# Second attention: values as weights in four column tiles, the result turned back by transposes, the output bias added by TensorE

## The chip, the cores and the metric

The kernel runs on one core of a Trainium2 chip. The metric is the device time of one execution in microseconds (us), the median of three runs. A core has TensorE (PE: matrix products, with weight loads listed apart as PEld), VectorE (DVE), ScalarE (ACT), GpSimd (POOL) and SyncE (SP, which issues DMAs). Each takes its own list of instructions in order and waits on semaphores that the others raise.

## What is computed

A block of two gated cross-attentions and two expert layers over 64 sequences of 128 tokens with width 128, against contexts of 77 tokens. The change touches only the second attention, which has 16 heads of width 8 and relative position tables for keys and values:

```python
def _L1_xattn_ref(query, key, value, Wq, bq, Wk, bk, Wv, bv, Wo, bo, rel_key_table, rel_value_table):
    q = (query @ Wq + bq).reshape(B, Sq, nh, hd).transpose(0, 2, 1, 3)
    k = (key @ Wk + bk).reshape(B, Sk, nh, hd).transpose(0, 2, 1, 3)
    v = (value @ Wv + bv).reshape(B, Sk, nh, hd).transpose(0, 2, 1, 3)
    scores = jnp.einsum('bhqd,bhkd->bhqk', q, k)
    rel_k = rel_key_table[ids]
    scores = scores + jnp.einsum('bhqd,qkd->bhqk', q, rel_k)
    scores = scores / jnp.sqrt(jnp.asarray(hd, scores.dtype))
    attn = jax.nn.softmax(scores, axis=-1)
    out = jnp.einsum('bhqk,bhkd->bhqd', attn, v)
    rel_v = rel_value_table[ids]
    out = out + jnp.einsum('bhqk,qkd->bhqd', attn, rel_v)
    out = out.transpose(0, 2, 1, 3).reshape(B, Sq, H)
    return out @ Wo + bo
...
x = x + jnp.tanh(g_xattn[1]) * _L1_xattn_ref(_layernorm(x, axis=-1), ctx_1024, ctx_1024, ...)
```

## The kernel before

The five stages of the block run one after another; the second attention is `relative_attention` (L1328). It works one sequence at a time. Every product in 16-bit floats is made of a high and a low part of each operand, so one product is three matmuls (`products`, L1407).

A *slot* handles one sequence's worth of every step, and `slots` (L65) writes the same slot for each n, sequences staggered over several slots: in slot n one finds scores of sequence n, the rest of the softmax of n - 1, the mix of n - 1, and the output of n - 3 and n - 4. Buffers come in pairs by the parity of n. Each engine has a `slot` function that lists its steps by hand, and this order is the order of execution: an instruction that waits holds back all behind it on its engine. No planner is involved.

The steps on the way, by engine:

- PE: `scores(n, u)` (L1476) for quarters u = 0 to 3, 20 matmuls each into one of two score banks; `turn(n, u)` (L1493), four transposes of the exponentials; `project` (L1459), the next sequences' queries, keys and values; `relative(n, u)` (L1502), probabilities times relative values; `mix(n, half)` (L1513), 16 matmuls for each half of the heads; `prep_turn`, `fin_turn` (L1530) and `fin_project` (L1537), the transposes of the input and of the result and the output projection.
- ACT: `exp` (L1619), `high_prob` (L1624, the high part of the turned probabilities), `copy_relative`, `high_parts` (L1592, high parts of keys, values and queries), `high_mixed` (L1644), `copy_xn`, `normalize`.
- DVE: `row_max` (L1772) and `subtract_max` (L1778) for each quarter, `low_prob` (L1786), `low_parts` (L1752, four instructions), `inverse_sum` (L1799) and `sum_parts` (L1806), which read the mix, `low_mixed` (L1793), `residual` (L1813), `statistics`.
- POOL: `mask_queries` (L1682), the queries spread by head, in two long instructions; `add_relative`, `divide`, `add_bias` (L1707).
- SP and ACT's queue move the queries and the relative values through memory to lay them out anew.

In the mix, one head's probabilities are the weights. They lie with the head innermost, `by_head = [t[:, :, :].rearrange("k g (c h) -> k (g c) h", h=NH) for t in prob_t[p]]` (L1520), so a head's 128 queries have a step of 16 elements. The values of the head stream through them: 8 high columns, a column of ones that gives the softmax's sum, 8 low columns and a zero. The result has queries in its partitions.

All eight PSUM banks are in use: two for scores, two for turns, one each for the preparation, relative, mix and the output (`fin_ps`).

Of the kernel before, what the change touches and what calls it, by code (L numbers as in the profile page):

```python
# [7 lines left out]
F16 = mybir.dt.float16  # L8
BF16 = mybir.dt.bfloat16
ALU = mybir.AluOpType  # L10
# [3 lines left out]
P = 128  # L14
D = 128
KC = 77
NH = 16
# [9 lines left out]
KT = KC + P - QC  # L27
QB = 2 * HD
# [1299 lines left out]
def relative_attention(nc, B, io, x_all, stats, mean, rstd, xn_shift, ident, gates, ctx_t, tables, q_dram, r_dram):  # L1328
# [6 lines left out]
    with ExitStack() as ctx:  # L1335
# [23 lines left out]
        value = [sb(f"value{p}", [KC, NH, 2 * (HD + 1)], F16) for p in range(2)]  # L1359
# [4 lines left out]
        rel_all = [sb(f"rel_all{p}", [P, QG, QC * HD]) for p in range(2)]  # L1364
        rel = [sb(f"rel{p}", [P, NH, HD]) for p in range(2)]
# [5 lines left out]
        sel, bias_rows = sb("sel", [P, P], F16), sb("bias_rows", [P, D], F16)  # L1371
        prob = [sb(f"prob{k}", [P, 4, KC]) for k in range(4)]
# [3 lines left out]
        prep_ps, rel_ps, mix_ps, fin_ps = ps("prep"), ps("rel"), ps("mix"), ps("fin")  # L1376
# [20 lines left out]
        mix_ready, rden_ready, summed = sem("mix_ready"), sem("rden_ready"), sem("summed")  # L1397
        rel_added, mixed_ready = sem("rel_added"), sem("mixed_ready")
        mixed_turned, mixed_high, mixed_low = sem("mixed_turned"), sem("mixed_high"), sem("mixed_low")
        y_ready, x_biased, x_ready = sem("y_ready"), sem("x_biased"), sem("x_ready")  # L1400
# [10 lines left out]
        with nc.Block(name="a1") as block:  # L1411
# [35 lines left out]
            def _(pe):  # L1447
# [65 lines left out]
                def mix(n, p, half):  # L1513
                    if inside(n, 0, B):
                        if half == 0:
                            pe.wait_ge(prob_low, 4 * n + 4)
                            pe.wait_ge(proj_low, n + 3)
                            wait(pe, summed, n)
                            wait(pe, rden_ready, n)
                        by_head = [t[:, :, :].rearrange("k g (c h) -> k (g c) h", h=NH) for t in prob_t[p]]  # L1520
                        for h in range(8 * half, 8 * half + 8):
                            own = mix_ps[:, 2 * (HD + 1) * h:2 * (HD + 1) * (h + 1)]
                            nc.tensor.matmul(own, by_head[0][:, :, h], value[p][:, h, :], start=True, stop=False,
                                             skip_group_check=True)
                            mm = nc.tensor.matmul(own[:, 0:HD + 1], by_head[1][:, :, h], value[p][:, h, 0:HD + 1],
                                                  start=False, stop=True, skip_group_check=True)
                        if half == 1:
                            mm.then_inc(mix_ready, 1)
# [455 lines left out]
```

## Time and profile before

| | |
|---|---|
| median of three runs | 2243.23 us (2242.27 to 2245.75) |
| the profiled execution | 2245.57 us, of which the span 2243.7 us |
| mean granted clock of PE | 0.966 of full speed |
| PE busy | 2083.9 us (93%) |
| DVE busy | 1932.0 us (86%) |
| ACT busy | 1553.9 us (69%) |
| POOL busy | 1599.4 us (71%) |

A row of a timeline gives the start in us from the span's start, the duration, the engine, the line, the operation and "out<-in"; brackets give the idle time before it and what ended it. Durations of matmuls include the way through the array, so the distance between starts, not the duration, is what a stream of them costs. The second attention lies between about 1212 and 1836 us.

### The profile page before, as it was taken

How to read it: one execution, taken by the hardware profiler on the slowest of the kernel's cores; microseconds unless marked ns; L12 is line 12 of the kernel's file. 1: busy time of each engine (PE TensorE's matmuls, PEld its weight loads, DVE VectorE, ACT ScalarE, POOL GpSimd, SP SyncE). 2: the span in 40 equal slices, each digit the busy share in tenths (PEclk: the TensorE clock that was granted, in tenths of full speed). 3: DMA queues.
4: the chain of work that ended last, by engine and by line, in shares of the span. 5: the costliest groups of instructions: out<-in, count | busy, mean ns of one | idle time of the engine just before them, and what ended most of it. 6: DMA issues, size and time to landing. Idle time of an engine off the chain costs nothing. (4 is left out here: it accounts for less than half of the span.)

```text
span 2243.7 us, 82073 instructions
## 1 busy us (share of the span) xinstructions
PE 2083.9 (93%) x28022; PEld 1634.7 (73%) x28022; DVE 1932.0 (86%) x4355; ACT 1553.9 (69%) x3446; POOL 1599.4 (71%) x1521
## 2 busy tenths in 40 slices
PE   3999999975999999999995999999999964999999
PEld 2788888843666666666664999999999962666666
DVE  5899999986888888888885888888888878888888
ACT  3788888863555555555563777777777755888887
POOL 1577777632666666666665999999999942888887
PEclk9999999976999999999997999999999987999999
DMA  5000000003322232222321455555455430000000
GB/s 156 9 6 6 6 6 6 7 1 78 99 89 79 83 89 76 86 84 78 89 65 36 78 80 80 80 78 77 77 77 77 78 71 1 11 14 14 9 14 14
DMA packets 476586, 121.39 MB, mean 54 GB/s; under 512 B 432023, under 2 KB 446999, under 8 KB 475748
## 3 DMA queue, kind: packets, MB, share of 16 engines
q1 hardware_dynamic: 344132, 86.86, 18.3%
q10 hardware_dynamic: 132384, 33.63, 6.6%
q8 instruction: 41, 0.67, 0.1%
q14 instruction: 29, 0.24, 0.0%
HBM read 106.51 MB, written 13.89 MB: 54 GB/s over the span
## 5 line engine op out<-in xcount | busy, mean ns | idle before, releaser
L1164 POOL TENSOR_TENSOR f_low<-f_hidden,f_high 128x512 f16<-128x512 f32 x336 | 442.4, 1322 | 217.7 <-ACT f_high L1096 215.9
L1122 DVE TENSOR_TENSOR f_hidden<-f_hidden,f_share 128x512 f32<-128x512 f32 x336 | 374.6, 1115 | 0.0
L1311 POOL TENSOR_TENSOR f_low<-f_hidden,f_high 128x512 f16<-128x512 f32 x256 | 296.9, 1161 | 82.9 <-ACT f_high L1254 82.6
L1102 ACT ACTIVATE f_act_out<-f_gate 128x512 f32<-128x512 f32 x336 | 200.6, 597 | 192.5 <-PE f_gate L1066 192.5
L1145 DVE SCALAR_TENSOR_TENSOR f_hidden<-f_up,f_act_out 128x512 f32<-128x512 f32 x336 | 229.8, 684 | 82.8 <-PE f_up L1066 50.9
L1687 POOL TENSOR_TENSOR a_q_head_high<-a_q_t_high,a_head_mask 128x2048 f16<-128x2048 f16 x64 | 233.0, 3641 | 55.7 <-PE a_score L1489 47.5
L1096 ACT ACTIVATE f_high<-f_hidden 128x512 f16<-128x512 f32 x336 | 210.8, 627 | 73.0 <-DVE f_hidden L1122 71.6
L1076 PE MATMUL f_y<-w_high,f_high 128*128 128x128 f16 x1344 | 243.4, 220 | 2.0 <-POOL f_low L1164 2.0
L1076 PE MATMUL f_y<-w_low,f_high 128*128 128x128 f16 x1344 | 243.4, 220 | 0.0
L1076 PE MATMUL f_y<-w_high,f_low 128*128 128x128 f16 x1344 | 243.4, 220 | 0.0
L1687 POOL TENSOR_TENSOR a_q_head_low<-a_q_t_low,a_head_mask 128x2048 f16<-128x2048 f16 x64 | 232.9, 3639 | 0.0
L1297 DVE SCALAR_TENSOR_TENSOR f_hidden<-f_in,f_act_out 128x512 f32<-128x512 f32 x256 | 175.9, 687 | 50.0 <-ACT f_act_out L1261 50.0
L1629 ACT ACTIVATE a_prob_t_high<-a_trans 77x512 f16<-77x512 f32 x256 | 152.0, 594 | 93.9 <-PE a_trans L1498 88.8
L1261 ACT ACTIVATE f_act_out<-f_in 128x512 f32<-128x512 f32 x256 | 153.0, 598 | 75.9 <-PE f_in L1223 70.3
L1790 DVE TENSOR_TENSOR a_prob_t_low<-a_trans,a_prob_t_high 77x512 f16<-77x512 f32 x256 | 175.1, 684 | 17.7 <-ACT a_prob_t_high L1629 5.8
L1487 PE MATMUL a_score<-a_k_t_high,a_q_head_high 128*128 128x77 f16 x1024 | 186.3, 201 | 2.8 <-POOL a_q_head_low L1687 2.8
L1235 PE MATMUL f_y<-w_high,f_high 128*128 128x128 f16 x1024 | 184.8, 219 | 2.2 <-DVE x_all L1275 0.6
L1489 PE MATMUL a_score<-table_low,a_q_pos 128*128 128x77 f16 x1024 | 186.7, 202 | 0.0
L1489 PE MATMUL a_score<-table_high,a_q_pos 128*128 128x77 f16 x1024 | 186.6, 201 | 0.0
L1487 PE MATMUL a_score<-a_k_t_high,a_q_head_low 128*128 128x77 f16 x1024 | 186.4, 201 | 0.0
L1487 PE MATMUL a_score<-a_k_t_low,a_q_head_high 128*128 128x77 f16 x1024 | 186.2, 201 | 0.0
L1235 PE MATMUL f_y<-w_high,f_low 128*128 128x128 f16 x1024 | 184.6, 219 | 0.0
(263 smaller groups left out, 8525.2 us busy)
## 6 DMA issues: line engine op xcount, KB each, us to landing
f_share<-expert_shares SPq DMA_DIRECT2D x128, 256.0 KB, 3.2
a_q_pos<-queries ACTq DMA_DIRECT2D x64, 512.0 KB, 3.9
f_share<-expert_shares SPq DMA_DIRECT2D x128, 128.0 KB, 3.0
relative_values<-a_rel_all SPq DMA_DIRECT2D x512, 8.0 KB, 1.7
x_all<-in_x SPq DMA_DIRECT2D x4, 1024.0 KB, 8.1
f_share<-expert_shares SPq DMA_DIRECT2D x128, 32.0 KB, 1.8
queries<-a_q_parts SPq DMA_DIRECT2D x64, 64.0 KB, 4.1
a_rel<-relative_values SPq DMA_DIRECT2D x64, 64.0 KB, 3.3
```

Of the source, the lines that this page charges most:

```text
L1076: mm = nc.tensor.matmul(dst, h[r][:, own], w_down[part][:, m, :], start=(m == 0 and t == 0 and k == 0), stop=(m == M - 1 and k == 2), skip ...
L1096: nc.scalar.activation(high[r][:, :], hidden[r][:, :], ACT.Copy).then_inc(high_ready, 1)
L1102: nc.scalar.activation(act_out[m % RING][:, :], gate_ps[m % BANKS][:, :], ACT.Silu, scale=1.0 / WSCALE).then_inc(act_ready, 1)
L1122: nc.vector.tensor_tensor(hidden[r][:, :], hidden[r][:, :], share[k][:, :, :].rearrange("p t q -> p (t q)"), ALU.mult).then_inc(scaled, 1)
L1145: nc.vector.scalar_tensor_tensor(out=hidden[r][:, :], in0=up_ps[m % BANKS][:, :], scalar=1.0 / WSCALE, in1=act_out[r][:, :], op0=ALU.mult, ...
L1164: nc.gpsimd.tensor_tensor(low[r][:, :], hidden[r][:, :], high[r][:, :], ALU.subtract).then_inc(low_ready, 1)
L1235: mm = nc.tensor.matmul(dst, h[m % RING][:, own], w_down[part][:, m, :], start=(c == 0 and t == 0 and k == 0), stop=(c == per - 1 and k == 2),
L1297: nc.vector.scalar_tensor_tensor(out=dst, in0=src, scalar=scalar, in1=a, op0=op, op1=ALU.mult).then_inc(hidden_ready, 1)
L1311: nc.gpsimd.tensor_tensor(low[k][:, :], hidden[k][:, :], high[k][:, :], ALU.subtract).then_inc(low_ready, 1)
L1487: nc.tensor.matmul(dst, q[:, QC * g:QC * (g + 1), :], t[:, :], start=(k == 0), stop=False)
L1489: mm = nc.tensor.matmul(dst, q_pos[p][:, g, :], key_table[k][:, 0, window], start=False, stop=(k == 1))
L1687: nc.gpsimd.tensor_tensor(q_head[p][k][:, :, :], q_t[p][k][:, :].unsqueeze(2).broadcast_to([P, P, NH]), head_mask[:, :].unsqueeze(1).broad ...
```

## The change

The diff swaps the roles in the mix. Values become the weights, 32 columns for a head (`VW`), and a head's probabilities are streamed. Four heads write to four strips of 32 partitions of a new bank `rows_ps`, each strip a column tile of PE's array. The result has head and width in its partitions, so ACT copies the bank to `mixed_rows` (`copy_rows`), and four transposes on PE (`mix_turn`) turn it back into `mix_ps`, where `inverse_sum` and `sum_parts` read it. The bank for the output, `fin_ps`, is now the same as `mix_ps`, and waits are added for that.

The output bias is split into a high and a low row, `out_rows`, and PE adds it with one more matmul in `fin_project`; POOL's `add_bias` goes. The slots of PE, ACT, DVE and POOL are reordered, and the last steps of a sequence (`fin_project`, `high_mixed`, `low_mixed`, `residual`, `statistics`) run for n - 3 where some ran for n - 4.

```diff
+QUARTERS, VW = 4, P // 4
...
-        value = [sb(f"value{p}", [KC, NH, 2 * (HD + 1)], F16) for p in range(2)]
+        value = [sb(f"value{p}", [KC, NH, VW], F16) for p in range(2)]
...
+        mixed_rows = sb("mixed_rows", [P, QUARTERS, P])
...
+        out_rows = sb("out_rows", [P, D], F16)
...
-        prep_ps, rel_ps, mix_ps, fin_ps = ps("prep"), ps("rel"), ps("mix"), ps("fin")
+        prep_ps, rel_ps, rows_ps, mix_ps = ps("prep"), ps("rel"), ps("rows"), ps("mix")
+        fin_ps = mix_ps
...
-                def mix(n, p, half):
-                    if inside(n, 0, B):
-                        if half == 0:
-                            pe.wait_ge(prob_low, 4 * n + 4)
-                            pe.wait_ge(proj_low, n + 3)
-                            wait(pe, summed, n)
-                            wait(pe, rden_ready, n)
+                def mix(n, p):
+                    if inside(n, 0, B):
+                        pe.wait_ge(prob_low, 4 * n + 4)
+                        pe.wait_ge(proj_low, n + 3)
+                        wait(pe, rows_copied, n)
                         by_head = [t[:, :, :].rearrange("k g (c h) -> k (g c) h", h=NH) for t in prob_t[p]]
-                        for h in range(8 * half, 8 * half + 8):
-                            own = mix_ps[:, 2 * (HD + 1) * h:2 * (HD + 1) * (h + 1)]
-                            nc.tensor.matmul(own, by_head[0][:, :, h], value[p][:, h, :], start=True, stop=False,
-                                             skip_group_check=True)
-                            mm = nc.tensor.matmul(own[:, 0:HD + 1], by_head[1][:, :, h], value[p][:, h, 0:HD + 1],
-                                                  start=False, stop=True, skip_group_check=True)
-                        if half == 1:
-                            mm.then_inc(mix_ready, 1)
+                        for u in range(QUARTERS):
+                            own = [rows_ps[VW * j:VW * (j + 1), P * u:P * (u + 1)] for j in range(4)]
+                            for j in range(4):
+                                nc.tensor.matmul(own[j], value[p][:, 4 * u + j, :], by_head[0][:, :, 4 * u + j],
+                                                 start=True, stop=False, skip_group_check=True)
+                            for j in range(4):
+                                mm = nc.tensor.matmul(own[j][0:HD + 1, :], value[p][:, 4 * u + j, 0:HD + 1],
+                                                      by_head[1][:, :, 4 * u + j], start=False, stop=True,
+                                                      skip_group_check=True)
+                        mm.then_inc(mix_ready, 1)
+
+                def mix_turn(n):
+                    if inside(n, 0, B):
+                        pe.wait_ge(rows_copied, n + 1)
+                        wait(pe, x_ready, n - 1)
+                        for u in range(QUARTERS):
+                            mm = nc.tensor.transpose(mix_ps[:, P * u:P * (u + 1)], mixed_rows[:, u, :], ident[:, :])
+                        mm.then_inc(rows_turned, 1)
 
                 def fin_turn(n, p):
                     if inside(n, 0, B):
                         pe.wait_ge(mixed_ready, n + 1)
+                        pe.wait_ge(summed, min(n + 2, B) if isinstance(n, int) else n + 2)
+                        pe.wait_ge(rden_ready, min(n + 2, B) if isinstance(n, int) else n + 2)
                         wait(pe, x_ready, n)
                         nc.tensor.transpose(fin_ps[:, 0:P], mixed[p][:, :, :].rearrange("q h d -> q (h d)"),
                                             ident[:, :]).then_inc(mixed_turned, 1)
...
                 def fin_project(n, p):
                     if inside(n, 0, B):
                         pe.wait_ge(mixed_low, n + 1)
+                        if isinstance(n, int) and n == 0:
+                            pe.wait_ge(out_bias, 4)
                         for k, (m, w) in enumerate(products(mixed_t[p], w_out)):
-                            mm = nc.tensor.matmul(fin_ps[:, 0:D], m[:, :], w[:, :], start=(k == 0), stop=(k == 2))
+                            nc.tensor.matmul(fin_ps[:, 0:D], m[:, :], w[:, :], start=(k == 0), stop=False)
+                        mm = nc.tensor.matmul(fin_ps[:, 0:D], sel[:, :], out_rows[:, :], start=False, stop=True)
                         mm.then_inc(y_ready, 1)
...
                     scores(n, p, 0)
                     turn(n - 1, 2)
                     project(n, p)
+                    mix_turn(n - 2)
                     relative(n - 1, o, 0)
                     scores(n, p, 1)
                     turn(n - 1, 3)
                     relative(n - 1, o, 1)
-                    fin_project(n - 4, p)
+                    fin_turn(n - 3, o)
                     scores(n, p, 2)
                     turn(n, 0)
                     relative(n - 1, o, 2)
-                    mix(n - 1, o, 0)
+                    fin_project(n - 3, o)
                     prep_turn(n + 3, o)
                     scores(n, p, 3)
                     turn(n, 1)
                     relative(n - 1, o, 3)
-                    mix(n - 1, o, 1)
-                    fin_turn(n - 3, o)
+                    mix(n - 1, o)
...
+                def copy_rows(n):
+                    if inside(n, 0, B):
+                        act.wait_ge(mix_ready, n + 1)
+                        wait(act, rows_turned, n)
+                        nc.scalar.activation(mixed_rows[:, :, :].rearrange("r u q -> r (u q)"), rows_ps[:, :],
+                                             ACT.Copy).then_inc(rows_copied, 1)
...
                 def slot(n, p):
                     o = 1 - p
                     high_prob(n - 1, o, 2)
+                    copy_rows(n - 2)
                     high_parts(n, p)
                     copy_relative(n - 1, o, 0)
                     exp(n, 0)
                     copy_relative(n - 1, o, 1)
                     exp(n, 1)
                     high_prob(n, p, 0)
+                    high_mixed(n - 3, o)
                     copy_relative(n - 1, o, 2)
                     exp(n, 2)
                     copy_xn(n + 3, o)
                     high_prob(n, p, 1)
                     copy_relative(n - 1, o, 3)
                     exp(n, 3)
-                    high_mixed(n - 3, o)
                     normalize(n + 4, p)
...
                 for p in range(2):
-                    for k in range(2):
-                        own = (HD + 1) * k + HD
-                        nc.gpsimd.memset(value[p][:, :, own:own + 1], 1.0 - k)
+                    nc.gpsimd.memset(value[p][:, :, HD:HD + 1], 1.0)
+                    nc.gpsimd.memset(value[p][:, :, 2 * HD + 1:VW], 0.0)
                     last = nc.gpsimd.memset(q_pos[p][:, :, :], 0.0)
                 last.then_inc(cleared, 1)
...
-                def add_bias(n):
-                    if inside(n, 0, B):
-                        pool.wait_ge(xn_ready, n + 1)
-                        nc.gpsimd.tensor_tensor(x_all[:, n, :], x_all[:, n, :], b_o[:, :], ALU.add).then_inc(x_biased, 1)
-
                 def slot(n, p):
                     o = 1 - p
+                    add_relative(n - 3, o)
+                    divide(n - 3, o)
                     mask_queries(n + 1, o)
-                    add_relative(n - 3, o)
-                    add_bias(n)
-                    divide(n - 3, o)
...
+                dve.wait_ge(weights_ready, 3)
+                nc.vector.tensor_copy(out_rows[:, :], b_o[:, :]).then_inc(out_bias, 1)
+                dve.wait_ge(out_bias, 1)
+                nc.vector.tensor_tensor(b_o[:, :], b_o[:, :], out_rows[:, :], ALU.subtract).then_inc(out_bias, 1)
+                dve.wait_ge(out_bias, 2)
+                nc.vector.tensor_scalar(b_o[:, :], b_o[:, :], ident[:, 1:2], None, ALU.mult).then_inc(out_bias, 1)
+                dve.wait_ge(out_bias, 3)
+                nc.vector.scalar_tensor_tensor(out=out_rows[:, :], in0=out_rows[:, :], scalar=ident[:, 0:1], in1=b_o[:, :],
+                                               op0=ALU.mult, op1=ALU.add).then_inc(out_bias, 1)
...
                 def inverse_sum(n, p):
                     if inside(n, 0, B):
-                        m = mix_ps[:, 0:2 * NH * (HD + 1)].rearrange("q (h d) -> q h d", h=NH)
-                        dve.wait_ge(mix_ready, n + 1)
+                        m = mix_ps[:, :].rearrange("q (h w) -> q h w", h=NH)
+                        dve.wait_ge(rows_turned, n + 1)
                         wait(dve, mixed_ready, n - 1)
                         nc.vector.reciprocal(rden[p][:, :], m[:, :, HD]).then_inc(rden_ready, 1)
 
                 def sum_parts(n, p):
                     if inside(n, 0, B):
-                        m = mix_ps[:, 0:2 * NH * (HD + 1)].rearrange("q (h a d) -> q h d a", h=NH, a=2)
-                        dve.wait_ge(mix_ready, n + 1)
+                        m = mix_ps[:, :].rearrange("q (h w) -> q h w", h=NH)[:, :, 0:2 * (HD + 1)]
+                        m = m.rearrange("q h (a d) -> q h d a", a=2)
+                        dve.wait_ge(rows_turned, n + 1)
                         wait(dve, mixed_turned, n - 1)
                         nc.vector.tensor_reduce(mixed[p][:, :, :], m[:, :, 0:HD, :], AX_X, ALU.add).then_inc(summed, 1)
 
                 def residual(n):
                     if inside(n, 0, B):
                         dve.wait_ge(y_ready, n + 1)
-                        dve.wait_ge(x_biased, n + 1)
                         nc.vector.tensor_tensor(x_all[:, n, :], x_all[:, n, :], fin_ps[:, 0:D],
                                                 ALU.add).then_inc(x_ready, 1)
...
                 def slot(n, p):
                     o = 1 - p
                     row_max(n, 0)
-                    low_mixed(n - 4, p)
                     subtract_max(n, 0)
                     low_prob(n - 1, o, 2)
+                    row_max(n, 1)
+                    subtract_max(n, 1)
                     inverse_sum(n - 2, p)
-                    row_max(n, 1)
+                    low_parts(n, p)
                     sum_parts(n - 2, p)
-                    subtract_max(n, 1)
                     low_prob(n - 1, o, 3)
-                    residual(n - 4)
-                    low_parts(n, p)
                     row_max(n, 2)
-                    statistics(n - 4)
                     subtract_max(n, 2)
+                    low_mixed(n - 3, o)
                     low_prob(n, p, 0)
+                    low_xn(n + 3, o)
                     row_max(n, 3)
-                    low_xn(n + 3, o)
                     subtract_max(n, 3)
+                    residual(n - 3)
                     low_prob(n, p, 1)
+                    statistics(n - 3)
```

In slot n, PE's `mix_turn` handles sequence n - 2, so it follows ACT's `copy_rows(n - 2)`; `fin_turn(n - 3)` additionally waits until `inverse_sum` and `sum_parts` of n - 2 are through. Not shown are the declarations of the new semaphores.

## Rows read from the trace of the kernel before

**Rows 1.** Busy time by stretch: length, then PE, PEld, DVE, ACT, POOL busy, clock, DMA

```profile
1500.00:1600.00 100.00, 100.00 (x2096) 98.60 (x2093) 87.69 (x239) 73.26 (x205) 91.28 (x55) 1.00 0.51 79
```

**Rows 2.** Timeline of POOL, the first of its long instructions, two slots apart

```profile
1504.67 3.64 POOL L1687 TENSOR_TENSOR a_q_head_high<-a_q_t_high,a_head_mask 128x2048 f16<-128x2048 f16 x1 [0.76 <-PE a_score L1489]
...
1523.17 3.64 POOL L1687 TENSOR_TENSOR a_q_head_high<-a_q_t_high,a_head_mask 128x2048 f16<-128x2048 f16 x1 [0.76 <-PE a_score L1489]
```

**Rows 3.** Timeline of PE, the first instruction of seven successive steps

```profile
1505.25 0.21 PE L1523 MATMUL a_mix<-a_value,a_prob_t_high 77*128 77x18 f16 x1
...
1506.26 0.31 PE L1534 MATMUL a_fin<-ident,a_mixed 128*128 128x128 f32 x1
1506.40 0.20 PE L1487 MATMUL a_score<-a_k_t_high,a_q_head_high 128*128 128x77 f16 x1
...
1507.10 0.64 PE L1498 MATMUL a_trans<-ident,a_prob 128*77 128x128 f32 x4
1507.57 0.20 PE L1456 MATMUL a_prep<-ctx_t_high,table_high 128*128 x1
...
1508.24 0.19 PE L1509 MATMUL a_rel<-table_high,a_prob_t_high 77*128 77x64 f16 x1
...
1508.59 0.20 PE L1487 MATMUL a_score<-a_k_t_high,a_q_head_high 128*128 128x77 f16 x1
```

**Rows 4.** Timeline of ACT in the same slot

```profile
1507.92 0.59 ACT L1629 ACTIVATE a_prob_t_high<-a_trans 77x512 f16<-77x512 f32 x1 [0.58 <-PE a_trans L1498]
1508.52 0.33 ACT L1598 ACTIVATE a_k_t_high<-a_prep,a_b_k 128x77 f16<-128x77 f32 x1
```

**Rows 5.** Timeline of DVE in the same slot

```profile
1507.30 0.48 DVE L1776 TENSOR_REDUCE a_top<-a_score 128x4 f32<-128x308 f32 x1 [0.76 <-PE a_score L1489]
...
1509.16 0.24 DVE L1804 RECIPROCAL a_rden<-a_mix 128x16 f32<-128x16 f32 x1
...
1509.89 0.41 DVE L1811 TENSOR_REDUCE a_mixed<-a_mix 128x128 f32<-128x256 f32 x1
...
1511.53 0.28 DVE L1757 TENSOR_TENSOR a_q_parts<-a_prep,a_q_parts 128x128 f16<-128x128 f32 x1
...
1512.39 0.47 DVE L1776 TENSOR_REDUCE a_top<-a_score 128x4 f32<-128x308 f32 x1
...
1512.98 0.48 DVE L1783 TENSOR_TENSOR a_prob<-a_score,a_top 128x308 f32<-128x308 f32 x1
1513.37 0.68 DVE L1790 TENSOR_TENSOR a_prob_t_low<-a_trans,a_prob_t_high 77x512 f16<-77x512 f32 x1
```

**Rows 6.** Timeline at the stage's end, where the output steps stand alone

```profile
1825.97 0.28 ACT L1648 ACTIVATE a_mixed_t_high<-a_fin 128x128 f16<-128x128 f32 x1 [0.88 <-PE a_fin L1534]
1826.28 0.29 DVE L1796 TENSOR_TENSOR a_mixed_t_low<-a_fin,a_mixed_t_high 128x128 f16<-128x128 f32 x1 [2.70 <-ACT a_mixed_t_high L1648]
...
1826.63 0.29 PE L1541 MATMUL a_fin<-a_w_out_high,a_mixed_t_high 128*128 128x128 f16 x1 [0.70 <-DVE a_mixed_t_low L1796]
```

**Rows 7.** Groups by line, 1325 to 2000 us: count, busy us, mean ns, idle before

```profile
L1523 PEld LDWEIGHTS a_mix<-a_value,a_prob_t_high 77*128 77x128 f16 x880 | 111.4, 164 | 0.0
...
L1509 PEld LDWEIGHTS a_rel<-table_high,a_prob_t_high 77*128 77x128 f16 x876 | 80.4, 97 | 5.8 <-issue 2.0
...
L840 ACT ACTIVATE r_xt<-r_turn_ps 128x512 f32<-128x512 f32 x16 | 10.0, 624 | 7.3 <-PE r_turn_ps L799 7.3
```

**Rows 8.** Timeline of PE in the two routers: matmuls in column tiles

```profile
478.90 1.08 PE L807 MATMUL r_rows_ps<-r_xt,r_w_rows 128*64 128x512 f32 x4
...
1846.54 1.06 PE L807 MATMUL r_rows_ps<-r_xt,r_w_rows 128*32 128x512 f32 x8 [0.28 <-ACT r_xt L840]
```

**Rows 9.** Busy time by stretch in the last router, columns as in rows 1

```profile
1845.00:1851.70 6.70, 4.31 (x30) 2.26 (x29) 6.04 (x17) 6.63 (x16) 5.86 (x7) 1.00 0.35 148
1851.70:1858.50 6.80, 3.58 (x26) 1.83 (x24) 6.51 (x23) 5.25 (x16) 2.76 (x4) 1.00 0.00 0
1858.50:1865.40 6.90, 5.65 (x24) 3.37 (x25) 6.65 (x23) 4.84 (x15) 0.77 (x1) 0.51 0.01 2
```

More of the change, by code:

```diff
@@ L1396, in relative_attention @@
         rel_ready, rel_copied = sem("rel_ready"), sem("rel_copied")
-        mix_ready, rden_ready, summed = sem("mix_ready"), sem("rden_ready"), sem("summed")
+        mix_ready, rows_copied, rows_turned = sem("mix_ready"), sem("rows_copied"), sem("rows_turned")
+        rden_ready, summed = sem("rden_ready"), sem("summed")
         rel_added, mixed_ready = sem("rel_added"), sem("mixed_ready")
         mixed_turned, mixed_high, mixed_low = sem("mixed_turned"), sem("mixed_high"), sem("mixed_low")
-        y_ready, x_biased, x_ready = sem("y_ready"), sem("x_biased"), sem("x_ready")
+        y_ready, x_ready, out_bias = sem("y_ready"), sem("x_ready"), sem("out_bias")
         SCALE = float(HD) ** -0.5
```

## Prediction

> **What bounds the kernel now.** I read in this order: busy time by stretch, one slot on each engine, then who waits for whom. By stretch, TensorE (PE) is busy for the whole of 100 us in the second attention at granted clock 1.00, while VectorE (DVE) has 87.69, ScalarE (ACT) 73.26 and GpSimd (POOL) 91.28 [rows 1]. POOL repeats every 9.25 us (1504.67 to 1523.17 is two slots) and waits 0.76 us in each for PE's scores [rows 2]: it follows PE. So a slot, one sequence of 128 queries, lasts as long as PE's list: 64 of them make the stage. One slot of PE read by start times [rows 3]: one quarter of scores 0.70 us (1506.40 to 1507.10), one turn 0.47, the projection 0.67 for 13 matmuls, one quarter of relative 0.35, the transpose fin_turn 0.14, and half of the mix 1.01 (1505.25 to 1506.26). Four quarters each of scores, turn and relative, two halves of mix, the projection, two small transposes and fin_project give 9.2: no gap. The reader should see that the idle times stand on the other side: ACT waits 0.58 us for a turn [rows 4], DVE 0.76 us for scores [rows 5], POOL 0.76, each for PE. PE waits for nobody because most of what it takes up (the exponentials of quarters 2 and 3, the probabilities, the result for the output) was begun a slot earlier.
>
> **The mix itself.** 32 matmuls in 2.02 us, 0.063 apart, with only 18 or 9 columns to stream; relative's twelve take 0.029 each with 64 columns. What is long is the weight load: 164 ns for probabilities taken with a step of 16 elements, 97 ns for relative's, which lie side by side [rows 7]. The change makes values the weights (short, side by side) and streams the stepped probabilities, 128 columns, in four column tiles. So 2.02 us go. What comes is eight rounds of four matmuls. That column tiles run side by side is seen in the routers: four passes in two tiles of 64 columns take 1.08 us, eight passes in four tiles of 32 columns take 1.06 [rows 8]. One round without penalty costs 0.67/13 = 0.052, so eight cost 0.42: the lower end. No row shows a stepped operand being streamed. If each of the 32 streams takes what the same elements take as weights and the tiles don't help, the cost is 32 x 0.063 = 2.02: the upper end. The step stretched the weight path 0.063/0.029 = 2.2 times; I take this factor, 8 x 0.052 x 2.2 = 0.92, and 0.13 for changing into and out of tiles, which no row shows, estimated as two hand-overs of 0.06 [rows 6]: 1.05 us. It is nearer the low end because the tiles' overlap has a row and their loss has none.
>
> The Trainium skill (SBUF — State Buffer, Specifications) says that accesses need at least two hits on a 16-byte line for full bandwidth; a step of 16 two-byte elements gives one. The longer weight load agrees, and by the rule alone the stream is slowed too, by an amount that the page doesn't give.
>
> **PE's other work.** Four transposes (mix_turn) are added, as many as in a turn: 0.47. One bias matmul: 0.05. PE's work per slot is then 9.25 - 2.02 + 0.47 + 0.05 + 1.05 = 8.80. Alone that would be a gain of 0.45 us a slot.
>
> **The waits that the new order adds.** Three steps now hand their result to another engine and want it back within the same slot, and PE takes its list in order, so all behind a wait waits too. I count from the start of a slot's first scores.
>
> First, mix_turn(n-2) waits for copy_rows(n-2) on ACT, which stands behind high_prob(n-1,2), which waits for turn(n-1,2) of this same slot. The turn starts at 0.70; high_prob starts 0.82 after it (1507.10 to 1507.92) and ACT's next 0.60 later [rows 3, 4]; a copy of 128x512 from PSUM takes 0.62 [rows 7]; 0.06 to reach PE, as from DVE's end 1826.57 to 1826.63 [rows 6]. mix_turn can start at 2.80. PE comes out of the projection at 1.84. Wait: 0.96 us. Behind it stand relative, scores(n,1) and so DVE, ACT and POOL.
>
> Second, fin_turn(n-3) now shares the bank of mix_ps and waits for sum_parts(n-2). On DVE sum_parts comes after row_max(n,1), subtract_max(n,1), inverse_sum and low_parts(n), so it waits for scores(n,1) of this slot. From the start of scores(n,1): 0.90 to the row maximum (1506.40 to 1507.30), 0.48 plus 0.03 for it, 0.39 to the next after a subtraction (1512.98 to 1513.37), reciprocal 0.24, the four low parts 0.86 (1511.53 to 1512.39), sum 0.41, and 0.06 to PE: 3.37 [rows 3, 5, 6]. PE has only scores, turn and relative in between: 1.52. Wait: 1.85 us. Behind it: scores(n,2).
>
> Third, fin_project(n-3) waits for low_mixed (DVE), after high_mixed (ACT), which stands behind high_prob(n,0), which waits for turn(n,0) just before on PE. From the turn's start: 0.82 + 0.60 to the start of high_mixed, 0.31 from its start to that of low_mixed, 0.35 from there to PE [rows 3, 4, 6]: 2.08. PE has turn and relative: 0.82. Wait: 1.26 us. DVE is no later: its subtraction of quarter 2 is over 0.5 us before. Behind it: prep_turn, scores(n,3), mix.
>
> These add, since they follow one another on one engine: 4.07 us. Pipelining on DVE and ACT could take 0.1 to 0.3 off the sum; queues busier than I see add as much. A gain is excluded: the waits are between instructions of the same slot, and no earlier start of either end is possible.
>
> **What costs nothing.** POOL loses add_bias, about 0.4 us, but already waits for PE, and its mask of 2 x 3.64 [rows 2] fits easily in a longer slot. If that cover were gone it would be the bound at about 8 us. ACT gains 0.62 on 73% of a slot. DVE's work is the same, with four maxima directly ahead of their subtractions. Both have room in the longer slot. SP's queues keep their order and get more time. The four DVE instructions that split the output bias run once, about 1.2 us at most. The value tile's pad is cleared once. residual loses its wait for POOL. The last projections come a slot earlier, but the stage's end hangs on the relative values' way through memory: I put it at nothing, give or take 5 us in all.
>
> **Sum.** 8.80 + 4.07 = 12.87 us a slot against 9.25: 3.62 more. The first two slots lack the steps, so 62 slots: 224 us. The profiled execution took 2245.57 (span 2243.7, 1.9 around it): 2470. It stands 0.1% above the median of 2243.23, so the median comes to 2467. With the mix at 0.42 a slot is 12.24 and the time 2428; at 2.02, 13.84 and 2528.
>
> **Rivals.**
>
> The gain arrives: PE stays the bound and the waits hide. The Trainium skill (TensorEngine Tiling (Array Packing), Performance Considerations) advises just this swap of stationary and streaming with 4x column tiling for a small right side, and warns in the same section that PSUM evacuation isn't sped up. In rows: PE's 7.75 + 0.42 = 8.17 us a slot, 1.08 less, 67 us: 2176. It decides if the copy, the sum and the low part are ready when PE comes, that is if ACT is done by 1.84 us rather than 2.80. For it: the tiles do overlap [rows 8]. Against it: all three chains begin with an instruction of the same slot. 4%.
>
> The tiles don't do what they should: stepped streams take turns. Then the mix costs 2.02 as before, transposes and bias come on top, and the waits stand: 2528. For it: the step's price on loads [rows 7]. 12%.
>
> The clock falls. With 8.8 us of work in 12.9, PE is busy 68% of a slot, and the waits lie close together in its middle. In the last router the granted clock stayed 1.00 after a stretch with PE busy 4.31 of 6.70 us and was 0.51 after one with 3.58 of 6.80 [rows 9]: 64% and 53%. [...] If an eighth to a quarter of PE's work ran at 1.2 GHz, 1.1 to 2.2 us a slot come on top: 2535 to 2605. 20%.
>
> One chain is shorter than read, or partly hidden: 2 us a slot instead of 3.6, 2370. 6%, a sixth of it with so much hidden that nothing is left.
>
> **How the numbers follow.** The three waits at full clock: 58%, by themselves 2425 to 2500. With the others: slower 0.95, the gain 0.04, and 0.01 for within 0.2%, about what a measurement of this kernel can tell from no change. The range 2410 to 2565 takes in the forecast's own, the stepped streams and the milder half of the clock case, and leaves out the gain, the short chain and the worse half of the clock: about 0.8.
>
> **What would show it.** In the changed kernel's profile: PE busy well under 100% in this stage, near 75% by records, which include each matmul's way through the array; a wait of mix's transposes for ACT's copy near 1.0 us in each slot, of fin_turn for DVE's sum near 1.9, of fin_project for DVE's low part near 1.3; scores every 12.9 us; the mix block near 1 us from its first start to the next scores. I'm wrong if PE's idle rows name none of these three, if the mix block is far from 1 us, or if the clock in this stage is under 1.00.

## The result, and the profile after

The changed kernel takes 2516.3 us (2514.39 to 2518.81) against 2244.0 before (2242.27 to 2245.75): 1.1214 times as long, 95% interval 1.1195 to 1.1234. The forecast was 2467, its range 2410 to 2565. Line numbers in rows are those of the kernel that the row is from.

Busy time by stretch in the second attention, the columns of [rows 1]:

```profile
1300.00:1400.00 100.00, 75.93 (x1468) 64.41 (x1465) 63.06 (x159) 53.15 (x149) 60.68 (x30) 1.00 0.34 52
1500.00:1600.00 100.00, 77.04 (x1465) 64.69 (x1462) 63.30 (x161) 52.13 (x146) 59.24 (x29) 0.98 0.33 51
```

In [rows 1] PE was busy for all of the stretch; now it has 77.04 of 100 us, at almost the same granted clock, and every other engine has fallen with it: DVE from 87.69 to 63.30, ACT from 73.26 to 52.13, POOL from 91.28 to 59.24. No engine is full. That is the picture of a list that waits for round trips, not of a new bound. Who waits for whom on PE, 1300 to 2000 us (total us, times, longest):

```profile
PE a_mix L1549 <- DVE a_mixed L1840: 86.2, 51, 1.7
PE a_mix L1558 <- DVE a_mixed_t_low L1824: 48.5, 51, 1.0
PE a_mix L1540 <- ACT a_mixed_rows L1666: 35.4, 52, 0.7
```

These are the three waits of the prediction, once a slot each, and there are no others. One slot on PE, the timeline's rows with a wait and the mix block:

```profile
1602.87 0.65 PE L1540 MATMUL a_mix<-ident,a_mixed_rows 128*128 128x128 f32 x4 [0.73 <-ACT a_mixed_rows L1666]
...
1607.08 0.30 PE L1549 MATMUL a_mix<-ident,a_mixed 128*128 128x128 f32 x1 [1.69 <-DVE a_mixed L1840]
...
1609.86 0.23 PE L1558 MATMUL a_mix<-a_w_out_high,a_mixed_t_high 128*128 128x128 f16 x1 [0.96 <-DVE a_mixed_t_low L1824]
...
1611.83 0.40 PE L1527 MATMUL a_rows<-a_prob_t_high,a_value 77*32 77x128 f16 x4
1612.04 0.42 PE L1530 MATMUL a_rows<-a_prob_t_low,a_value 77*9 77x128 f16 x4
1612.27 0.42 PE L1527 MATMUL a_rows<-a_prob_t_high,a_value 77*32 77x128 f16 x4
...
1613.44 0.42 PE L1530 MATMUL a_rows<-a_prob_t_low,a_value 77*9 77x128 f16 x4
...
1616.44 0.66 PE L1540 MATMUL a_mix<-ident,a_mixed_rows 128*128 128x128 f32 x4 [0.63 <-ACT a_mixed_rows L1666]
```

The idle time in brackets begins when the last product has left the array. What the list loses is 0.16 more: from start to start the projection takes 1.56 where its work is 0.67, the two quarters of relative ahead of fin_turn and fin_project 2.21 and 1.47 where theirs is 0.35. The waits are 0.89, 1.85 and 1.12, together 3.86 us; in every second slot the first is 0.80 (the 0.63 in brackets of the last row), so that the mean is 3.82. The mix block's eight rounds start 0.23 apart, and the block runs from 1611.83 to the next scores at 1613.79: 1.96, with 0.09 more at its entry (relative ahead of it takes 0.44 instead of 0.35). The slot from one mix_turn to the next is 1616.44 - 1602.87 = 13.57 us and ends in the shorter first wait: 9.80 of work and 3.77 of waits. With the longer one it is 13.67, in the mean 13.62.

### The profile page after: what moved, and what is told of

Its sections match the earlier page's. It is cut to its first block and busy times, and to the rows that moved or that the text cites. A ratio compares the mean times of both kernels' runs of the same rounds, so it can differ in the third digit from the quotient of the medians.

```text
span 2517.0 us, 82668 instructions
## 1 busy us (share of the span) xinstructions
PE 2155.1 (86%) x28342; PEld 1611.8 (64%) x28342; DVE 1966.6 (78%) x4359; ACT 1580.4 (63%) x3510; POOL 1578.1 (63%) x1457
## 5 line engine op out<-in xcount | busy, mean ns | idle before, releaser
L1804 DVE TENSOR_REDUCE a_top<-a_score 128x4 f32<-128x308 f32 x256 | 122.5, 479 | 236.8 <-PE a_score L1494 231.1
L1077 PE MATMUL f_y<-w_high,f_low 128*128 128x128 f16 x1344 | 242.4, 219 | 0.0
```

What stands on the lines that cost most here:

```text
L1077: mm = nc.tensor.matmul(dst, h[r][:, own], w_down[part][:, m, :], start=(m == 0 and t == 0 and k == 0), stop=(m == M - 1 and k == 2), skip ...
```

## The experiments

Unless said otherwise each is an edit of the changed kernel, and saving means against 2516.3 us. A slot is the distance of one step's starts in the timeline. The first six experiments were timed once each; kernels that were timed more often spread over 2 to 9 us, less than any saving read here.

**Probabilities side by side.** Only the moving operand of the mix is changed: for each head it takes 128 elements that lie next to each other, so that other rows of the probabilities are mixed.

```diff
-  nc.tensor.matmul(own[j], value[p][:, 4 * u + j, :], by_head[0][:, :, 4 * u + j],
+  nc.tensor.matmul(own[j], value[p][:, 4 * u + j, :], prob_t[p][0][:, 4 * u + j, :],
...
```

> The changed kernel, but the mix streams 128 probabilities that lie side by side (one query group's 128 rows, prob_t[p][:, g, :]) in place of one head's with a step of 16 elements; same shapes, same four tiles, so the result of the mix is that of other rows. The mix took 1.96 us a slot (eight rounds of about 0.22). Theory A, the step makes the streams slow: eight rounds of 0.052 to 0.06, a mix of 0.45 to 0.6 us, 1.4 us less in each of 62 slots, about 2430 us. Theory B, column tiles with 128 streamed columns don't overlap: the mix stays near 1.9 and the time near 2516.

Measured 2456.9 us. Timeline of the mix block, first two rounds and the last:

```profile
1612.82 0.24 PE L1526 MATMUL a_rows<-a_prob_t_high,a_value 77*32 77x128 f16 x4
1612.89 0.23 PE L1529 MATMUL a_rows<-a_prob_t_low,a_value 77*9 77x128 f16 x4
...
1613.22 0.23 PE L1529 MATMUL a_rows<-a_prob_t_low,a_value 77*9 77x128 f16 x4
```

Rounds are 0.056 apart instead of 0.23, the block takes 0.56 us instead of 1.96. So the step of 16 elements is what the block costs: a round takes 4.1 times as long. Of 62 x 1.40 = 87 us only 59 came back. The three waits are as long as before, and a fourth is new, ahead of the scores behind the mix in every second slot (total us, times, longest, 1300 to 2000 us):

```profile
PE a_score L1492 <- issue: 6.0, 24, 0.3
```

From start to start it costs 0.3 us every second time, some 10 us in the stage; what ends it the profile doesn't show. Most of the rest goes with the clock:

```profile
1300.00:1400.00 100.00, 74.52 (x1503) 69.03 (x1499) 66.18 (x170) 54.05 (x151) 58.11 (x31) 0.91 0.37 57
1500.00:1600.00 100.00, 72.41 (x1618) 67.33 (x1614) 70.05 (x178) 57.42 (x161) 65.20 (x33) 1.00 0.38 58
```

A mean clock of 0.91 is 18 us of the 100 at 1.2 GHz. Added over the seven stretches from 1300 to 2000 it is 54 us; the changed kernel has 4. The forecast's third rival, a falling clock, is met by the experiment and not by the change. Less work with the same waits isn't enough for it: the second kernel of the next part has both, and its granted clock is 1.00 in six of these stretches and 0.98 in one.

**One strip instead of four.** Four heads that follow each other use the same 32 partitions, so their streams share one column tile; first with the step, then side by side.

```diff
-  own = [rows_ps[VW * j:VW * (j + 1), P * u:P * (u + 1)] for j in range(4)]
+  own = [rows_ps[VW * u:VW * (u + 1), P * j:P * (j + 1)] for j in range(4)]
...
```

> The changed kernel, stepped streams as there, but four heads in a row go to the same strip of the array (the same column tile), so no two neighbours can overlap; result unchanged. Theory A1, each stepped stream is slow by itself (about 0.21 us for 128 columns) and the four tiles do overlap: 32 x 0.21 = 6.7 us a mix, 4.8 us more a slot, about 2810 us. Theory A2, a stepped stream alone runs at 0.052 to 0.06 and four at once only share that rate: 32 x 0.06 = 1.9 us, no change, about 2516. Between them (0.11 each): 3.5 us, about 2610.

> Both edits: side-by-side probabilities (so again the mix of other rows) and one strip at a time. It is the control: one tile, no step, 32 x 0.052 to 0.06 = 1.7 to 1.9 us a mix by every theory, about 2505 to 2516 us. Against the first run it gives what four tiles are worth; against the second what the step costs one stream.

Measured 2784.24 and 2478.92 us. Streams that follow each other in one tile, first with the step, then (another kernel's timeline) side by side:

```profile
1604.21 0.39 PE L1527 MATMUL a_rows<-a_prob_t_high,a_value 77*32 77x128 f16 x1
1604.42 0.41 PE L1529 MATMUL a_rows<-a_prob_t_low,a_value 77*9 77x128 f16 x1
1604.65 0.41 PE L1527 MATMUL a_rows<-a_prob_t_high,a_value 77*32 77x128 f16 x1
```

```profile
1611.50 0.23 PE L1526 MATMUL a_rows<-a_prob_t_high,a_value 77*32 77x128 f16 x1
1611.56 0.22 PE L1528 MATMUL a_rows<-a_prob_t_low,a_value 77*9 77x128 f16 x1
1611.62 0.22 PE L1526 MATMUL a_rows<-a_prob_t_high,a_value 77*32 77x128 f16 x1
```

One stepped stream alone takes 0.23 us, and so do four in four tiles; one side by side takes 0.056, and so do four. The tiles overlap fully, with the step or without. The rival "stepped streams take turns" therefore falls, though its number was near: 2528 was forecast from a block of 2.02 us, and the block is that long since each stream is slow by itself. The blocks in one strip, 4.68 and 1.32 us, are shorter than the 32 streams that both expectations counted, since a strip's last streams run beside the next strip's first. So the second kernel came out below its 2505, and that the first lies near its 2810 is luck: its block is 2.72 us longer than in the changed kernel, 62 x 2.72 = 169 us, and the time 268. The rest goes with the clock, here over one block and behind it, in the columns of [rows 1]:

```profile
1604.20:1608.80 4.60, 4.60 (x35) 2.22 (x32) 1.36 (x4) 1.49 (x4) 4.60 (x2) 1.00 0.16 11
1609.00:1612.00 3.00, 3.00 (x34) 2.93 (x34) 0.95 (x2) 0.52 (x2) 1.77 (x1) 0.50 0.12 25
```

By the records PE was busy for the whole block, with stepped streams one at a time, and the clock behind it was 1.2 GHz all the same.

**Each wait by itself.** Three moves in the lists, one at a time: on DVE, inverse_sum and sum_parts ahead of row_max(n, 1); on ACT high_mixed ahead of high_prob(n, 0) and on DVE low_mixed ahead of row_max(n, 2); on ACT copy_rows ahead of high_prob(n - 1, 2).

```diff
+                    inverse_sum(n - 2, p)
+                    sum_parts(n - 2, p)
                     row_max(n, 1)
                     subtract_max(n, 1)
-                    inverse_sum(n - 2, p)
                     low_parts(n, p)
-                    sum_parts(n - 2, p)
```

> The changed kernel with inverse_sum and sum_parts ahead of row_max(n,1), subtract_max(n,1) and low_parts on DVE. If the wait of fin_turn for sum_parts (1.85 us a slot) is one of three that add up, it goes, the other two stay at 0.9 and 1.1, the slot falls from 13.6 to 11.75 and the time by 62 x 1.85 = 115 us to about 2400. If the waits overlap or DVE is late anyway, the other waits grow and the time stays within 30 us of 2516.

> The changed kernel with high_mixed ahead of high_prob(n,0) on ACT and low_mixed ahead of row_max(n,2) on DVE. If fin_project's wait for low_mixed (1.12 us a slot) stands by itself, it goes and the time falls by 62 x 1.12 = 69 us to about 2447. If it hides behind another, 2500 or more.

> The changed kernel with copy_rows ahead of high_prob(n-1,2) on ACT. If mix_turn's wait for the copy (0.89 us a slot) stands by itself, it goes and the time falls by 62 x 0.89 = 55 us to about 2461. If it hides behind another, 2500 or more.

Measured 2424.34, 2450.36 and 2475.64 us. What PE waits for, 1300 to 2000 us, in this order, one fence for each:

```profile
PE a_mix L1558 <- DVE a_mixed_t_low L1824: 75.5, 58, 1.3
PE a_mix L1540 <- ACT a_mixed_rows L1666: 40.1, 58, 1.2
```

```profile
PE a_mix L1549 <- DVE a_mixed L1840: 94.6, 56, 1.7
PE a_mix L1540 <- ACT a_mixed_rows L1666: 37.0, 55, 0.7
```

```profile
PE a_mix L1549 <- DVE a_mixed L1840: 89.6, 53, 1.7
PE a_mix L1558 <- DVE a_mixed_t_low L1824: 48.5, 54, 1.0
```

Each move takes exactly its own row away. The savings are 92, 66 and 41 us; 62 slots times the waits would be 115, 69 and 55. In the first the third wait grows from 0.96 to 1.33 a slot (75.5/58 = 1.30 in the mean), 62 x 0.37 = 23 us, and 115 - 23 = 92. The second is whole. In the third the clock takes a part back, though PE does the same work with one wait less: its mean over three of the stretches from 1300 to 2000 is 0.93, 0.91 and 0.93, and over all seven 66 us are at 1.2 GHz.

**All three moves.**

> The three moves together. If the waits add up and nothing else is late, PE is the bound again with 13.59 - 3.86 = 9.73 us a slot against 9.22 before: 62 x 0.5 = 32 us slower than before, about 2276 us. If DVE, with its four maxima directly ahead of their subtractions, or ACT is late next, a wait remains and the time lies 30 us or more above that.

Measured 2309.64 us (2307.67 to 2310.14), 1.0293 times the kernel before, 1.0276 to 1.031. Busy time by stretch, and PE's remaining wait:

```profile
1500.00:1600.00 100.00, 96.94 (x1949) 83.62 (x1946) 80.51 (x213) 72.39 (x195) 79.84 (x38) 1.00 0.46 69
```

```profile
PE a_mix L1558 <- DVE a_mixed_t_low L1824: 19.9, 57, 0.7
```

PE is all but full at full clock, the slot is 10.26 us. This is the expectation's second branch: a wait remains, and the time lies 34 us above 2276. The waits could give 62 x 3.82 = 237 us; 207 came, and the 0.50 that is left at fin_project (0.34 in brackets) is 31. So three moves of a line or two each undo most of the loss. What remains against before, about 1.0 us a slot, is half this wait and half PE's work: 9.76 against 9.25.

**The bias alone.** The kernel before, with only the output bias as a fourth matmul and POOL's add_bias taken out.

```diff
...
-  mm = nc.tensor.matmul(fin_ps[:, 0:D], m[:, :], w[:, :], start=(k == 0), stop=(k == 2))
+  nc.tensor.matmul(fin_ps[:, 0:D], m[:, :], w[:, :], start=(k == 0), stop=False)
+  mm = nc.tensor.matmul(fin_ps[:, 0:D], sel[:, :], out_rows[:, :], start=False, stop=True)
...
```

> The kernel before with one part of the change alone: the output bias added by a fourth matmul in fin_project, POOL's add_bias gone. Theory (POOL follows PE, PE is the bound): one more matmul of 0.05 us in 64 slots, 3.2 us more: 2246.5 against 2243.4, and POOL's wait for scores grows from 0.76 to about 1.2 us a slot. Rival (add_bias on POOL holds somebody up, or slows VectorE while both run): the time falls, 2235 or less.

Measured 1.0018 times the kernel before, 1.0009 to 1.0027, which is 2 to 6 us. Timeline, the bias matmul behind the third product, and POOL's mask:

```profile
1501.76 0.22 PE L1544 MATMUL a_fin<-a_w_out_high,a_mixed_t_low 128*128 128x128 f16 x1
1501.81 0.22 PE L1545 MATMUL a_fin<-a_out_rows,a_sel 128*128 128x128 f16 x1
...
1514.80 3.64 POOL L1691 TENSOR_TENSOR a_q_head_high<-a_q_t_high,a_head_mask 128x2048 f16<-128x2048 f16 x1 [1.19 <-PE a_score L1490]
```

The work taken from POOL turned into waiting (0.76 in [rows 2], 1.19 here) and the matmul of 0.05 us into time. This part of the change is a small loss in any case, because POOL follows PE.

**Runs of eight.** If a stream is slow because its elements lie alone, it need not lie side by side as a whole. With a permuted identity the turn itself puts eight elements of a head, 16 bytes, next to each other; the three moves are kept.

```diff
+  nc.vector.tensor_copy(by_head_ident[:, :].rearrange("r (h c) -> r h c", h=NH),
+                        ident[:, :].rearrange("r (c h) -> r h c", h=NH))
...
-  by_head = [t[:, :, :].rearrange("k g (c h) -> k (g c) h", h=NH) for t in prob_t[p]]
+  by_head = [t[:, :, :].rearrange("k g (h c) -> k h g c", h=NH) for t in prob_t[p]]
...
-  sp.dma_start(r_written[p][c], rel_all[p][NH * c:NH * (c + 1), :, HD * c:HD * (c + 1)]
+  sp.dma_start(r_written[p][c], rel_all[p][c:P:QC, :, HD * c:HD * (c + 1)]
```

> The changed kernel with the three moves, and in the turns an identity with its columns permuted, so that a query group's probabilities lie by head: one head's stream then has runs of 8 elements that lie side by side (16 bytes) instead of single elements with a step of 16. Theory A (a stream is slow because every element is fetched alone; runs of 16 bytes are enough): the mix block falls from 1.96 to about 0.56 us, PE's work from 9.73 to 8.33 us a slot, the slot from 10.26 to about 9.0, since VectorE's own list of 8.3 us is then nearly as long: 2309.6 - 62 x 1.26 = 2231 us. Theory B (any stream with a step pays, whatever its runs): block 1.96 and 2310 us as without the permuted turn.

> The kernel with runs of 8, and low_mixed one place earlier on VectorE, ahead of low_prob of quarter 3. Theory A with PE the bound: the last wait, 0.50 us at fin_project, goes, 62 x 0.5 = 31 us less than without this move, at most down to PE's work of 8.33 us a slot: about 2200. Rival (VectorE's list is the bound by then): no more than 5 us less. With theory B for the stream: 2280.

Measured 2274.74 us (1.0139 times before, 1.0124 to 1.0155) and, with low_mixed one place earlier, 2275.98. The mix of the first:

```profile
1544.17 0.24 PE L1528 MATMUL a_rows<-a_prob_t_high,a_value 77*32 77x128 f16 x4
1544.23 0.23 PE L1531 MATMUL a_rows<-a_prob_t_low,a_value 77*9 77x128 f16 x4
1544.29 0.23 PE L1528 MATMUL a_rows<-a_prob_t_high,a_value 77*32 77x128 f16 x4
```

Rounds are 0.057 apart, as side by side: runs of 16 bytes stream at the full rate, as theory A had it, and PE's work is about 8.4 us a slot, 0.9 less than before. But the slot is 9.60 in the mean and not 9.0, and PE has a new wait, here from 1300 to 1700 us, and POOL's only wait beside it:

```profile
PE a_score L1493 <- POOL a_q_head_low L1713: 25.4, 32, 1.2
```

```profile
POOL a_mixed L1722 <- DMA a_rel<-relative_values: 60.4, 41, 2.0
```

SP's timeline in the kernel before, then SP's and POOL's in the one with runs:

```profile
1506.12 3.76 SPq L1431 DMA_DIRECT2D relative_values<-a_rel_all  x8
1511.13 0.34 SPq L1437 DMA_DIRECT2D a_rel<-relative_values  x1
```

```profile
1603.57 5.42 SPq L1437 DMA_DIRECT2D relative_values<-a_rel_all  x8
...
1604.60 0.46 POOL L1722 TENSOR_TENSOR a_mixed<-a_mixed,a_rel 128x128 f32<-128x128 f32 x1 [1.75 <-DMA a_rel<-relative_values]
...
1612.08 0.34 SPq L1443 DMA_DIRECT2D a_rel<-relative_values  x1
...
1613.88 0.46 POOL L1722 TENSOR_TENSOR a_mixed<-a_mixed,a_rel 128x128 f32<-128x128 f32 x1 [1.15 <-DMA a_rel<-relative_values]
```

The same eight writes now take their rows from partitions eight apart. From the first write's issue to the read's it is 8.51 us instead of 5.01 (5.01 also with the three moves alone): 1.66 in the issuing, the rest in landing, where the queries' read (issued at 1607.30) runs at the same time; the two aren't told apart. POOL waits for the values, 60.4/41 = 1.47 us a slot in the mean, masks behind them, and the next scores wait for the mask. Its list is 1613.88 - 1604.60 - 1.15 = 8.13 us, and with the mean wait that is the whole slot of 9.60. With the three moves alone POOL already waited 1.09 for the values, but then 0.99 for PE's scores; in the shorter slot this room is gone. In the second kernel low_mixed came earlier and the time stayed, as its rival said. PE's waits there:

```profile
PE a_score L1493 <- POOL a_q_head_low L1713: 21.1, 26, 1.4
PE a_score L1493 <- DVE a_prob L1814: 17.7, 16, 1.2
```

The wait for low_mixed, 14.3 us in the first kernel, is gone, and that for VectorE's subtraction has grown from 3.1 to 17.7. So the rival's reason, VectorE's list, has rows too; which of the two holds the slot isn't told apart.

**Two tries to free POOL.** On the second of these kernels: the two masks around add_relative and divide, which handle a sequence one slot earlier. On the first: the same without going earlier, SP's list reordered (the read behind the first write, the queries' write last) and statistics moved.

```diff
-                    add_relative(n - 3, o)
-                    divide(n - 3, o)
-                    mask_queries(n + 1, o)
+                    mask_queries(n + 1, o, 0)
+                    add_relative(n - 2, p)
+                    divide(n - 2, p)
+                    mask_queries(n + 1, o, 1)
...
```

> The kernel with runs of 8 and four moves, and on POOL the two masks taken apart: the high half of mask_queries(n + 1), then add_relative and divide of n - 2 (the step that before came as n - 3 in the next slot), then the low half. Theory (POOL's list now sets the slot: it waits 1.2 to 1.8 us for the relative values' way through memory, then adds, divides and masks for 8.15 us, and the next scores wait for the mask): the relative values arrive under the first half, POOL waits only for scores, and the slot falls from 9.59 us to between PE's list of 8.3 and 8.9: about 8.8, so 2276 - 62 x 0.8 = 2226 us. Rival (VectorE's list of 8.3 us with its waits sets the slot as much): 9.3 us a slot and 2258.

> The kernel with runs of 8 and the three moves, with what its trace shows late taken off: the eight writes of the relative values take 5.4 us of SP's queue and 3.1 us more to land there (3.75 and 1.25 without the permuted turn), so the values come back 19 us after the last relative product, adding and masking on POOL included, and the next scores but one wait for that: 9.6 us a slot, half of it. Here SP issues the read of the sequence before behind the first of the eight writes, so that the landing lies under the next slot, and the queries' write goes last; POOL adds and divides n - 3 between the two masks instead of ahead of both; statistics goes to n - 4, behind sum_parts. Theory (that loop sets the slot): POOL waits under 0.2 us for the relative values, and the slot falls from 9.60 to what VectorE's list takes, 8.9 to 9.1: 2274.7 - 62 x 0.6 = 2237 us, within 2230 to 2243. Rival (the loop is not the bound, VectorE and TensorE hold each other up): 9.4 or more a slot, 2262 or more.

Measured 2494.81 and 2582.12 us: neither theory, nor what either rival gave as its reason. POOL's timeline of the first, ACT's of the second:

```profile
1631.45 0.45 POOL L1722 TENSOR_TENSOR a_mixed<-a_mixed,a_rel 128x128 f32<-128x128 f32 x1 [8.66 <-DMA a_rel<-relative_values]
```

```profile
1610.48 0.37 ACTq L1604 DMA_DIRECT2D a_q_pos<-queries  x1
1610.97 0.38 ACT L1661 ACTIVATE a_rel_all<-a_rel 128x256 f32<-128x256 f32 x1 [3.81 <-DMA queries<-a_q_parts]
```

In the first, the values of n - 2 are not back yet, and POOL stands 8.66 us in every second slot. In the second, the queries' write left SP behind the writes (1607.26), and ACT, which issues the read of these queries in its list, stood 3.81 us for its landing with copies and exponentials behind it. PE's longest wait there, 1300 to 1900 us, is the one for ACT:

```profile
PE a_rel L1516 <- ACT a_rel_all L1661: 150.5, 41, 4.7
```

The granted clock falls in both, to 0.83 to 0.86 and 0.81 to 0.86 in the stretches from 1300 to 2000. I had counted what a move does for the step that is moved, and not who waits for what it was moved past. That PE waits for POOL in the kernels with runs is in their rows; that the values' way through memory is the whole reason, and what the slot would be without it, stays open. The order of the kernel before on POOL, both masks ahead of add_relative, was not run with the runs. No version here is faster than the kernel before.

## Why the prediction was right, and where its sum was off

- **The bound and the mechanism**: right. PE's list was full before; afterwards it has exactly the three named waits, and each of them goes with its own move.
- **The waits**: 0.96, 1.85 and 1.26 forecast; 0.89 and 0.80 in turn, 1.85 and 1.12 found. The sum of 4.07 against 3.82 in the mean is inside the 0.1 to 0.3 allowed for pipelining. No chain was hidden or much shorter than read.
- **PE's other work**: right. mix_turn takes 0.49 with its hand-over against 0.47; the bias has its 0.05, and alone it costs 2 to 6 us.
- **The mix itself**: the term that was mis-sized, and by the prediction's own sign, a mix block far from 1 us, the part that was wrong. It was put at 8 x 0.052 x 2.2 + 0.13 = 1.05 us and is 2.05, of which 1.96 is the block. The overlap of the tiles was right, the hand-over is 0.09 where 0.13 was allowed. The step that failed is the factor 2.2, taken from how far apart matmuls start behind stepped weight loads (the loads themselves, 164 against 97 ns in [rows 7], are 1.7 times as long) and carried over to streams: streamed, the same step costs 4.1. The upper end, 2.02, was the better value, for another reason than the one given for it. The Trainium skill (SBUF — State Buffer, Specifications) wants two hits on a 16-byte line for full bandwidth; single elements 32 bytes apart and runs of 16 bytes fall on the two sides of that, and the rows agree with 0.23 against 0.056 us.
- **The sum**: 12.87 forecast, 13.57 and 13.67 in turn found, 13.62 in the mean. The mix gives +1.00 and the waits -0.25: 0.75, or 46 of the 49 us between 2467 and 2516. About 2 more are two slots of 14.7 us in which the granted clock fell to 1.2 GHz for a part (hence the 0.98 above). The two errors have opposite signs: with the waits as forecast the time would lie 15 us further off.
- **The rivals**: the clock held in the changed kernel but for those two slots; what held it isn't shown. Its mean from 1300 to 2000 us is 1.00 there, 0.96 with a shorter mix and 0.95 with the same mix and one wait less, and PE's busy time, 530, 515 and 562 of 700 us, doesn't put them in this order. So the 20% for this rival can't be called well or badly weighed. The gain never arrives: even with all three waits nearly gone the kernel is 2.9% slower, and with runs of eight beside that 1.4%. The Trainium skill (TensorEngine Tiling (Array Packing), Performance Considerations) advises the swap of operands with column tiles, and warns that tiling doesn't speed up the way out of PSUM. The tiles do overlap fully in the rows here, and the kernel is slower all the same; the copy out of PSUM takes 0.58 us and ends in a wait, but the move that puts it first on ACT takes that wait away.

## What to carry to other kernels

When an operand changes sides, price it on the new side: the step that put matmuls 2.2 times as far apart as weights made a stream 4.1 times as long, and a turn that leaves runs of 16 bytes brings the stream back to its full rate, at a price elsewhere (here the writes of the relative values). When a step is handed to another engine and wanted back in the same slot, find the instruction ahead of it in that engine's list and what this one waits for; here three moves of a line or two are worth 207 us. And before moving a step, or a DMA, list who waits for each thing that it is moved past.

## What the runs showed of the hardware beyond that

A stream of 128 16-bit columns takes 0.056 us side by side, 0.057 in runs of eight elements (16 bytes), and 0.23 with every element 32 bytes from the next; other steps were not run. Four column tiles at once take as long as one, side by side and with the step. Eight DMA writes whose source rows lie eight partitions apart took 0.68 us each to issue, against 0.47 from neighbouring partitions. Behind 4.6 us of stepped streams one at a time, in which PE's records leave no gap, the granted clock was 0.50. And less work for PE can give back less than its length: 87 us taken out of the mix saved 59, with 54 of 700 us at 1.2 GHz.
